# TensorE's cross-attention steps 3 to 6 written out instead of run as a register loop

## What was changed

The loop over a register becomes a Python `range`, so that the body is emitted four times with integers for i, n, m and mo. The semaphore thresholds become constants and the loop's counter, compare and branch are gone. The body tests for integers in a few places (steps 0 and 1 and group 7), and none of these tests is true for i of 3 to 6, so matmuls and waits stay the same ones in the same order. TensorE's program is longer by three copies of the body.

```diff
@@ -870,7 +870,7 @@
             b_step(1, 2, 0, None)
             bias_row()
             b_step(2, 3, 1, 0)
-            with pe.Fori(3, G - 1) as i:
+            for i in range(3, G - 1):
                 b_step(i, i + 1, i - 1, i - 2)
             i, z, m, mo = G - 1, G - 1, G - 2, G - 3
```

## What the kernel has to compute

```python
x = x + self_attention(layernorm(x))          # 8 heads of 64, RoPE, causal window of 64
x = x + cross_attention(layernorm(x), ctx)    # 16 heads of 64, causal, softmax, output product
h = einsum('btd,hd->bth', layernorm(x), ternary(W_fc))
h = layernorm(gelu(h)) * ln_w + ln_b
x = x + einsum('bth,dh->btd', h, ternary(W_proj))
```

## The kernel as it stood

| what | value |
|---|---|
| time, median of 3 runs | 516.52 us (516.02 to 516.86) |
| the profiled execution: its own time / span | 515.45 us / 513.5 us |
| PE busy | 499.8 us, 97% of the span, 5318 matmuls |
| PEld busy | 450.2 us, 88% |
| ACT / DVE / POOL busy | 363.4 / 347.4 / 251.2 us (71% / 68% / 49%) |
| granted TensorE clock | full in all 40 slices |
| instruction queues q8 and q14 | 32 packets, 0.52 MB and 20 packets, 0.16 MB |
| share of the chain that ended last | PE 79%, DVE 9%, ACT 5%, issue 3% |

### Its profile

The page is one execution under the profiler, slowest core; times in us unless marked ns, Lnnn a source line. Parts: engine busy times, 40 slices in busy tenths (PEclk is TensorE's granted clock), DMA queues, the critical chain, the costliest instruction groups (busy, mean ns, idle before and its releaser), DMA issues.

```text
span 513.5 us, 15014 instructions
## 1 busy us (share of the span) xinstructions
PE 499.8 (97%) x5318; PEld 450.2 (88%) x5318; DVE 347.4 (68%) x1500; ACT 363.4 (71%) x1149; POOL 251.2 (49%) x249
## 2 busy tenths in 40 slices
PE   8879999999999999999999999999999999999997
PEld 8768988998899898898898899899989989988797
DVE  4988877977754453678785576577658557465686
ACT  4277676767776788977776786787777778676832
POOL 2877778677753332322661463345155236333650
PEclk9999999999999999999999999999999999999999
DMA  8501110111010400000000000000002000000001
GB/s 270 186 2 43 44 43 3 42 43 42 1 65 1 160 27 2 22 2 2 22 2 2 1 22 3 0 20 0 0 0 82 0 21 1 0 21 1 1 2 63
DMA packets 11172, 16.23 MB, mean 32 GB/s; under 512 B 752, under 2 KB 9200, under 8 KB 11120
## 3 DMA queue, kind: packets, MB, share of 16 engines
q1 hardware_dynamic: 11120, 15.54, 8.8%
HBM read 13.44 MB, written 2.10 MB: 30 GB/s over the span
## 4 chain that ended last, share of the span: by engine, by line
PE 79%; DVE 9%; ACT 5%; issue 3%; DMA 1%; POOL 1%; SPq 0%; DVEq 0%; ACTq 0%
PE ps_p L407 13%; PE ps_p L409 11%; PE ps_p L408 11%; PE ps_o L434 8%; PE ps_s L562 6%; PE ps_t L445 5%; PE ps_x L407 3%; PE ps_x L408 3%; PE ps_x L409 3%; ACT prob L946 3%; PE ps_p L581 2%; PE ps_p L582 2%; PE ps_x L617 2%; PE ps_x L618 2%; PE ps_p L504 2%
## 5 line engine op out<-in xcount | busy, mean ns | idle before, releaser
L946 ACT ACTIVATE prob<-prob,mx 128x128 f32<-128x128 f32 x384 | 149.1, 394 | 28.1 <-DVE mx L1300 28.1
L1704 POOL TENSOR_TENSOR prob<-prob,rc 128x512 f32<-128x512 f32 x96 | 102.2, 1072 | 114.4 <-DVE rc L1307 112.4
L946 ACT ACTIVATION_READ_ACCUMULATOR prob<-prob,mx 128x1 f32 x384 | 73.9, 192 | 0.0
L928 ACT ACTIVATE probT<-ps_t 128x512 f32<-128x512 f32 x96 | 52.0, 597 | 18.4 <-PE ps_t L445 17.9
L1300 DVE CUSTOM_DVE_ANT_0 prob<-ps_s,mask_c 128x128 f32<-128x128 f32 x256 | 56.7, 286 | 9.0 <-issue 5.8
L1311 DVE TENSOR_TENSOR ol<-ps_o,oh 128x512 fp32r<-128x512 f32 x48 | 32.8, 682 | 29.4 <-ACT oh L928 29.4
L1711 POOL TENSOR_TENSOR ropec<-ropec,ropes 128x256 f32<-128x256 f32 x64 | 46.6, 754 | 4.4 <-DVE ropes L1328 4.4
L1788 POOL TENSOR_TENSOR grstd<-gvareps,neghalf 128x1 f32<-128x1 f32 x16 | 8.8, 552 | 65.8 <-DVE gvareps L1496 65.8
L1792 POOL TENSOR_TENSOR g<-g,lnw_bc 128x1024 f32<-128x1024 f32 x14 | 33.7, 2404 | 8.1 <-DVE g L1501 8.1
L434 PE MATMUL ps_o<-probT,vB 128*64 128x128 f32 x512 | 36.5, 280 | 1.2 <-ACT probT L928 0.8
L407 PE MATMUL ps_p<-ch,w 128*128 128x256 f32 x128 | 36.5, 285 | 0.5 <-ACT q_t L1064 0.4
(11 more groups left out here) (253 smaller groups left out, 1659.4 us busy)
## 6 DMA issues: line engine op xcount, KB each, us to landing
stage<-wx SPq DMA_DIRECT2D x8, 512.0 KB, 3.3
craw<-ctxT SPq DMA_DIRECT2D x8, 256.0 KB, 2.6
out<-x_sb SPq DMA_DIRECT2D x7, 256.0 KB, 2.2
x_sb<-x SPq DMA_DIRECT2D x1, 1536.0 KB, 11.2
w1raw<-wqkv SPq DMA_DIRECT2D x2, 512.0 KB, 7.5
fraw<-wfcT SPq DMA_DIRECT2D x1, 1024.0 KB, 4.9
fraw<-wprojT SPq DMA_DIRECT2D x1, 1024.0 KB, 8.8
x_sb<-x SPq DMA_DIRECT2D x2, 256.0 KB, 4.9
```

What stands on the lines that cost most here:

```text
L928: return nc.scalar.activation(out, in_, ACT.Copy)
L946: last = nc.scalar.activation(p, p, ACT.Exp, bias=mx[:, t % 4, h:h + 1], scale=-1.0, accum_out=sm[:, t % 4, h:h + 1])
L1704: tt(p, p, bcast(rc[:, t % 4, :], P), ALU.mult).then_inc(ph.normed, 1)
```

## Forecast, written ahead of the run

The prediction took TensorE's own stream of matmuls as the limit where the change acts. It put all gains together at 0.1 us, so 516.52 - 0.1 gave 516.4 us, with a range of 515.5 to 517.4 us.

## Timing with the edit

The kernel needs nearly the same time, 0.28% more.

| | before | written out |
|---|---|---|
| median, 13 runs each | 516.02 us | 517.34 us |
| ratio, 95% interval | | 1.0028 (1.0015 to 1.0041) |
| the profiled execution: its time / span | 515.45 / 513.5 us | 517.96 / 516.1 us |
| its mean granted clock | 1.000 | 0.993 |
| PE busy, matmuls | 499.8 us, 5318 | 501.2 us, 5318 |

Written out, the kernel is slower by about 0.3%. A second set of runs gave 516.94 us (11 runs) against 515.97 us (35 runs), ratio 1.0017 (1.0007 to 1.0027). The same matmuls run, and the longer program shows as 11 more packets of instructions.

A forecast was written before the change was run, and what follows sets the result against it.

The forecast's parts named there:

- the term for the waits: Loop steps: no cost for waits moving to other instructions was named; the sum held only a gain of 0.1 us.
- Step 2 as a control: Same 451 matmuls already written with constants: 43.61 us, 0.3 us longer than a loop step, so constants show no advantage.
- TensorE's stream is the limit there: In the three loop steps shown, PE is busy for all of 43.31 to 43.33 us, with no idle time.
- the register arithmetic is hidden: In the loop, arithmetic for semaphore thresholds is done ahead of a full matmul queue; constants show no advantage.
- the jump back lies on the path, at up to 0.09 us a time: Between loop steps: three jumps, entry and exit at 0.09 us each can give at most 0.45 us.
- The way in which it might come out slower: Three new copies: late-fetched code repeats a 2.0 us pause, giving 518.5 us; slower by over 0.2% had chance 0.14.
- The size: Whole kernel: 516.52 us less 0.1 us gives 516.4 us; faster by over 0.2% had chance 0.12.
- no change over 0.2%: Whole kernel: the time stays within 0.2% of the kernel before, chance 0.74.

## Looking back

### Why the prediction was wrong

The main cause first. Written out with constants, the loop's steps lose 0.13 to 0.18 us each, 0.5 to 0.7 us over four steps, and most of it because the waits are put on other instructions. At two places in each step TensorE really waits, once for ACT's copy of q_t and once for DVE's copy of k_t. In the loop the wait that blocks rides on the weight load of the next matmul. Written out it moves to a semaphore instruction ahead of that load, 0.077 us pass between the two, and the load comes 0.064 us later than before. Two such places in four steps are 0.51 us. With all constants kept and only those blocking waits written first, the steps went back from 43.47 us to 43.28 us in one trace and 43.34 us in another (mean of four steps; 43.30 us in the loop).

The whole time can be split by the granted clock of each execution, because the kernels here show three sorts: the clock is full throughout (mean 0.999 or 1.000), it falls briefly (mean 0.996 or 0.997), or it falls for longer (mean 0.993). Mean spans, us (executions):

| kernel | full clock | short fall | longer fall |
|---|---|---|---|
| before | 513.19 (22) | 514.38 (36) | none |
| written out | 514.10 (6) | 515.16 (15) | 516.20 (3) |
| written out, blocking waits first at two places | 513.17 (7) | 514.62 (14) | 515.27 (3) |

At like clock, writing out costs 0.91 us (full) and 0.78 us (short fall), and the order of the waits gives back 0.93, 0.54 and 0.93 us of it. A least-squares fit over these executions and those of the other edits, with one term for each kernel and one for each depth of the clock's fall, gives +0.84 us (0.21 either way) for writing out and +0.15 us (0.21 either way) once the two waits are mended. So the waits carry most of the loss, and what is left can't be told from nothing. Two limits stay. Between the two sets of runs the kernel before itself moved from 512.95 to 513.48 us at full clock, and 13 of the 24 written-out executions have no execution of the kernel before with a known clock beside them. Within the same sets alone the fit gives +0.75 us (0.28 either way) and +0.10 us (0.20 either way). And the direct count in the traces (0.5 to 0.7 us) is a little less than the 0.84 us; that difference stays open.

The kernel before took 515.94 us on average over these 58 executions and the changed one 517.04 us over 24. Of these 1.1 us, 0.84 us are the loss at like clock and the other 0.26 us more and longer falls of the clock. The measured medians, 516.02 and 517.34 us, can't be split so, because only one clock of the kernel before was recorded there.

Point by point:

- **The step that failed** is the term for the waits. The forecast summed only what constants take away, a gain of 0.1 us, and put at nothing, without saying so, what they add. The change also rewrote which instruction carries each wait: TensorE's 148 register and branch instructions are gone, but the trace has 56 semaphore instructions more (333 against 277), 14 a step, and two of them in each step carry the wait that blocks. That cost 0.5 us at the two places, out of a whole loss at like clock of 0.84 us (0.21 either way).
- **Step 2 as a control** was where it could have been seen. It runs the same 451 matmuls, already written with constants, in 43.61 us, 0.3 us more than a step of the loop. The forecast read this as "constants show no advantage" and stopped. It was a measurement of the outcome with its sign: across the same two places step 2 already had pitches of 0.430 and 0.419 us from weight load to weight load, and the loop's steps 0.367 and 0.356 us. Not all of the 0.3 us carries over, only these 0.13 us, but a gap-by-gap comparison of the two kinds of step in the trace of before would have forecast a loss of 0.5 us.
- **That TensorE's stream is the limit there** was right, and so was that the register arithmetic is hidden: its 140 register instructions took 5.0 us over the loop's four steps, and PE was busy for all of their 173.19 us. That it runs ahead of a full queue fits the records: when the branch started, 16 weight loads that stand ahead of it in the program had not started yet, the same number at all four.
- **That the jump back lies on the path, at up to 0.09 us a time,** was wrong, though close to nothing either way. The gap at that place is 0.33 us without the jump and 0.32 us with it, and the branch runs 3.4 us ahead of it. That gap belongs to the matmuls and waits that stand there in any form.
- **The way in which it might come out slower** had the wrong mechanism. It was fresh code fetched late, at 2.0 us, after the one unexplained pause of that length in the self-attention steps. No second such pause came. The longer program with the blocking waits written first was as fast as the kernel before (+0.15 us, 0.21 either way).
- **The size**: 516.4 us was forecast with 0.1 us gained, and 517.34 us measured. That is inside the stated range of 515.5 to 517.4 us, but the sum started from 516.52 us, the median of three runs; the median of 13 is 516.02 us, and the same widths around that would have ended at 516.9 us. Against 516.02 us the kernel lost about 0.3%, where a gain of 0.02% was forecast and no change over 0.2% held most likely. That the number fell inside the range is luck.
- **The profiled executions** mislead by themselves. Of the 2.6 us between their spans, 2.1 us are a fall of the clock near 35 us, 255 us ahead of the change. The kernel before has a fall in 36 of 58 executions and the changed one in 18 of 24. A short one costs 1.2 us in the kernel before (513.19 to 514.38 us) and 1.1 us in the changed one (514.10 to 515.16 us); the profiled execution had a longer one. It is not shown that the change makes it more frequent.

### What to carry to other kernels

Before a loop over a register is written out on the engine that sets the time, look at the waits in front of its instructions. The jump itself may cost nothing, as here, where it ran 3.4 us ahead of the matmuls. With constants, try the wait that ends last written first. Here it then rode on the weight load, and the pitch at the two places went from 0.431 and 0.419 us to 0.367 and 0.355 us. Read the result in the trace ("issue" as releaser where an engine's name stood). Where a kernel has the same step in both forms, compare their gaps one by one, not only their totals. And take out what the clock did, execution by execution, before a difference of 0.3% is explained.

### What the runs showed of the hardware

- In steps 3 to 6 written out, each weight load with two to four waits ahead of it (27 a step) carried the wait written first. With the blocking wait written first at the two places, the load carried that one.
- With the blocking wait on a semaphore instruction ahead of the weight load, that instruction took 0.051 us, 0.077 us passed from its start to the load's, and the load came 0.064 us later than with the wait on the load itself. With the blocking wait on the first of a register, a semaphore and another register instruction, 0.28 to 0.31 us passed from it to the load.
- The loop's branch on TensorE took 0.21 to 0.24 us where it jumped back and 0.08 us at the loop's end, and cost the matmuls nothing, since it ran 3.4 us ahead of the next step's first matmul and the starts of the matmuls until then were at most 0.24 us apart, but for the gap of 0.32 to 0.33 us that the written-out form has too.
- Three more copies of a step of 451 matmuls, 0.18 MB of instructions more, produced no pause of TensorE.
- In three of the profiled executions the clock fell to 0.50 of full speed near 35 us, twice for 3.4 us and once for 6.8 us, just after a stretch in which PE was busy for 3.3 to 3.4 of 5 us. In the five that kept the full clock it was busy for 2.9 to 3.5 of 5 us there, so that share does not tell the two apart. The longer fall (mean clock 0.993) was seen in 9 of 83 executions of the changed kernel and the edits together, and in none of the 58 of the kernel before; why is open. The same kernel kept the full clock in some executions (22 of 58 of the kernel before) and not in others.
